# Moving two identity adds off VectorE in a Newton-Schulz inverse on one Trainium2 core

## The chip, the cores and the metric

The kernel runs on one NeuronCore of one Trainium2 chip. The engines are named as in the profile: PE is TensorE (its weight loads are listed apart, as PEld), DVE is VectorE, ACT is ScalarE, POOL is GpSimd, and SP only issues transfers. The metric is the time of one execution on the device, in microseconds (us); lower is better. Three runs of the kernel before gave 4357.38, 4357.41 and 4357.73 us, median 4357.41.

## The reference

The input is a batch of 64 images with 16 channels of 128 x 128 in float32. Four layers follow, each adding to its input a function of the group-normalised input (8 groups of 2 channels). The change lies in the first layer, in which every channel is taken as a 128 x 128 matrix and five steps of Newton-Schulz iteration towards its inverse are made:

```
def _L0_conv_ref(W, num_iters):
    absW = jnp.abs(W)
    norm1 = jnp.max(jnp.sum(absW, axis=-2), axis=-1)
    norminf = jnp.max(jnp.sum(absW, axis=-1), axis=-1)
    scale = (norm1 * norminf)[..., None, None]
    X = jnp.swapaxes(W, -1, -2) / scale
    two_I = 2.0 * jnp.eye(n, dtype=W.dtype)
    for _ in range(num_iters):
        X = jnp.matmul(X, two_I - jnp.matmul(W, X))
    return X

x = x + _L0_conv_ref(_gn(x), 5)
x = x + _L1_conv_ref(_gn(x), ...)   # int8-quantised 3x3 convolution
x = x + _L2_conv_ref(_gn(x), ...)   # 5-tap diagonal convolution
x = x + _L3_conv_ref(_gn(x), ...)   # circular 3x3 convolution
```

## The kernel before

The program has two stages, one after the other. The first does layer 0 for the 64 images and writes the result to a scratch array in memory; it fills the first 2.3 thousandths of a second or so. The second does the three convolutions; the change does not touch it.

**The arithmetic of the first stage.** With E = I - WX the five steps are a polynomial in powers of E. The kernel forms U = E squared, then U squared, U cubed and the sixth power of U, and puts the rest together as a product of short sums. Each power needs one matrix product for each of the 16 channels. The channels go in four quads: quad q is four channels, whose four 128 x 128 products fill one PSUM bank of 512 columns, `banks[q]`. Products in order for an image i: `square_e` (L857), `square_u` (L865), `cube_u` (L872), `e_times_x` (L881), `sixth_u` (L890), `four_terms` (L898, product K), `all_terms` (L907, product P) and `last_product` (L916). For image i+1 the transposes (L818) and the Gram products (`grams`, L832) stand between them, and a few tiny products serve the group norm: `mean` (L798), `var` (L805), `norm_transpose` (L840) and `norm_broadcast` (L845).

**The two identity adds.** After `four_terms` DVE reads K from the bank and writes P3 = K + I (`one_k`, L556). `all_terms` multiplies P3 by the sum S. DVE reads the product and writes P2 = P + I (`one_p`, L563), and `last_product` multiplies P2 by the start value X. DVE then adds that to the image (`final`, L629). I is `idt` read again for each of the four channels.

**Who does what beside PE.** ACT copies products out of PSUM (`copy_out`, L439), scales the Gram products (`first_y`, L429), copies transposes (`transposed`, L446), takes absolute distances for a later quantisation (`distance`, L414), takes square roots (L407) and writes the normalised image i+2 into W (`normalise`, L457, eight instructions). POOL adds powers (`sum12`, `sum123`), adds I to the sixth power (`one_u6`, L352), forms E (`first_e`, L336) and does the small arithmetic of the group norms (`squares`, `add_eps`, `deviation`). DVE also does statistics (L525), row and column sums (L596, L618), the norm product (`scale`, L582 to L589) and `reach` (L638).

**What sets the order.** Nothing schedules: each engine's list is written out by hand in its own `step(i, h, slot)`, and every engine works through its list strictly in that order. Engines meet only at counting semaphores (`wait_ge`, `then_inc`). Three of them matter here. `c_ready` counts finished `scale` calls; `mean(0, n)` on PE waits for `c_ready` to be n, so in step i `mean(0, i+2)` waits for `scale(i+1)`, which DVE does in the same step after the fourth `first_v` (L603). `w_done` counts finished `normalise` calls; `transposes(n, 0, 1)` on PE waits for it. `k1_new` and `p_sb` say that P3 and P2 are written. The tiles P1, P2, P3 and S are single; W and YX have two buffers and X four.

Of the kernel before, what the change touches and what calls it, by code (L numbers as in the profile page):

```python
# [19 lines left out]
H = 128  # L20
C = 16
G = 8
# [19 lines left out]
def conv_net(nc, x, ident, gmat, gsel, w1, w1h, w2, w2h, w3, w3h, scale_w, bias, x1d, out):  # L42
# [39 lines left out]
    with keep:  # L82
# [3 lines left out]
        def sem(name):  # L86
            return keep.enter_context(nc.semaphore(name))
# [47 lines left out]
        with mem:  # L135
            def sb(name, shape, dt=f32):
                return mem.enter_context(nc.sbuf_tensor(name, shape, dt))
# [5 lines left out]
            P2 = sb("P2", [H, C, H])  # L143
            P3 = sb("P3", [H, C, H])
            S = sb("S", [H, C, H])
            AD = sb("AD", [H, G, CPG * H])
            nm1 = sb("nm1", [H, G])
            st0 = sb("st0", [H, G, 6])
# [51 lines left out]
            u3_ps, u3_sb = sem("u3_ps"), sem("u3_sb")  # L200
            u6_ps, u6_sb = sem("u6_ps"), sem("u6_sb")
            h_new = sem("h_new")
            k_ps = sem("k_ps")
            p_ps, p_sb = sem("p_ps"), sem("p_sb")
            a_new, s_new, q_new, r_new, k1_new = sem("a_new"), sem("s_new"), sem("q_new"), sem("r_new"), sem("k1_new")
            k4_ps = sem("k4_ps")
            out_ps = sem("out_ps")
            abs_dev = sem("abs_dev")
            reached = sem("reached")
            neg_mean = sem("neg_mean")  # L210
# [25 lines left out]
            with nc.Block() as block:  # L236
# [32 lines left out]
                def _(pool):  # L269
# [29 lines left out]
                    def add_eps(k, n):  # L299
                        pool.wait_ge(var_raw[k], n + 1)  # L300
                        nc.gpsimd.tensor_scalar(ve[k][:, :], ve[k][:, :], EPS, None, ALU.add).then_inc(var_sb[k], 1)
# [30 lines left out]
                    def first_e(n, odd, q):  # L332

                        pool.wait_ge(y0_ready, QUADS * n + q + 1)
                        e = quad(YX[odd], q)[:, :, 0:H]
                        nc.gpsimd.tensor_tensor(e, eyes, e, ALU.subtract).then_inc(a_new, 1)  # L336
# [12 lines left out]
                    def one_u6(i, q):  # L349

                        pool.wait_ge(u6_sb, QUADS * i + q + 1)
                        nc.gpsimd.tensor_tensor(quad(P2, q), quad(P2, q), eyes, ALU.add).then_inc(r_new, 1)  # L352

                    def step(i, h, slot):

                        odd = slot % 2
                        prep, post, ahead = known(i + 1), known(i - 1), known(i + 2)
                        for q in range(QUADS):
                            sum12(i, q)
                        if post:  # L360
                            squares(1, i - 1)
                        for q in range(QUADS):
                            sum123(i, q)
                        for q in range(QUADS):
                            one_u6(i, q)
                        if ahead:
                            squares(0, i + 2)
                        if post:
                            add_eps(1, i - 1)
                        if prep:  # L370
                            first_e(i + 1, 1 - odd, 0)
                        if ahead:
                            add_eps(0, i + 2)
                        if post:
                            deviation(1, i - 1)
                        if prep:
                            first_e(i + 1, 1 - odd, 1)
                        if ahead:
                            deviation(0, i + 2)
                        if prep:  # L380
                            first_e(i + 1, 1 - odd, 2)
                            first_e(i + 1, 1 - odd, 3)
                        if 4 <= i < 4 + len(PADS):
                            zero_pads(i - 4)

# [18 lines left out]
                def _(act):  # L404
                    def sqrt(k, n):
                        act.wait_ge(var_sb[k], n + 1)
                        nc.scalar.activation(sd[k][:, :], ve[k][:, :], ACT.Sqrt).then_inc(sqrt_done[k], 1)  # L407
# [55 lines left out]
                    def step(i, h, slot):  # L463
                        odd, before = slot % 2, (slot - 1) % SLOTS
                        prep, post, ahead = known(i + 1), known(i - 1), known(i + 2)
                        for q in range(QUADS):
                            copy_out(i, q, P1, u_ps, u_sb)
                            if prep and q in (1, 2):
                                transposed(i + 1, 1 - odd, q - 1)
                        for q in range(QUADS):  # L470
                            copy_out(i, q, P2, u2_ps, u2_sb)
                            if prep and q in (0, 1):
                                transposed(i + 1, 1 - odd, q + 2)
                        for q in range(QUADS):
                            copy_out(i, q, P3, u3_ps, u3_sb)
                        if post:
                            for g in range(G):
                                distance(i - 1, before, g)
                        for q in range(QUADS):
                            copy_out(i, q, P2, u6_ps, u6_sb, s_new)  # L480
                        if prep:
                            first_y(i + 1, 1 - odd, 0, 0, 4)
                            first_y(i + 1, 1 - odd, 1, 0, 4)
                        if post:
                            sqrt(1, i - 1)
                        if ahead:
                            sqrt(0, i + 2)
                        if prep:
                            first_y(i + 1, 1 - odd, 2, 0, 4)
                            first_y(i + 1, 1 - odd, 3, 0, 4)  # L490
                        if ahead:
                            for g in range(G):
                                normalise(i + 2, (slot + 2) % SLOTS, g)

                    act.wait_ge(const_loaded, 16 * 5)
                    sqrt(0, 0)
                    for g in range(G):
                        normalise(0, 0, g)
# [20 lines left out]
                def _(dve):  # L519
# [26 lines left out]
                    def inverse(k, n):  # L546
                        dve.wait_ge(sqrt_done[k], n + 1)
                        nc.vector.reciprocal(ra[k][:, :], sd[k][:, :]).then_inc(inv_new[k], 1)

                    eyes = idt[:, :].unsqueeze(1).broadcast_to([H, 4, H])  # L550

                    def one_k(i, q):

                        dve.wait_ge(k_ps, QUADS * i + q + 1)
                        dve.wait_ge(q_new, QUADS * i + q + 1)
                        nc.vector.tensor_tensor(P3[:, 4 * q:4 * q + 4, :],  # L556
                                                banks[q][:, :].rearrange("p (m w) -> p m w", m=4), eyes,
                                                ALU.add).then_inc(k1_new, 1)

                    def one_p(i, q):  # L560

                        dve.wait_ge(p_ps, QUADS * i + q + 1)
                        nc.vector.tensor_tensor(P2[:, 4 * q:4 * q + 4, :],  # L563
                                                banks[q][:, :].rearrange("p (m w) -> p m w", m=4), eyes,
                                                ALU.add).then_inc(p_sb, 1)

                    def norms(n):

# [66 lines left out]
                    def reach(n):  # L635

                        dve.wait_ge(abs_dev, n + 1)
                        nc.vector.tensor_reduce(dev1[:, n, :], AD[:, :, :], AX.X, ALU.max).then_inc(reached, 1)  # L638

# [9 lines left out]
                    def step(i, h, slot):  # L649
# [31 lines left out]
                            var_sum(1, i - 1)  # L681
                        if ahead:
                            mean_sum(0, m)
                        if post:
                            reach(i - 1)
                        for q in range(QUADS):
                            one_k(i, q)
                        if post:
                            inverse(1, i - 1)
                        if ahead:  # L690
                            var_sum(0, m)
                        one_p(i, 0)
                        one_p(i, 1)
                        if ahead:
                            inverse(0, m)
                        one_p(i, 2)
                        one_p(i, 3)
                        for q in range(QUADS):
                            final(i, odd, slot, q)

# [89 lines left out]
                def _(pe):  # L790
# [110 lines left out]

                    def all_terms(i, q):

                        pe.wait_ge(k1_new, QUADS * i + q + 1)
                        pe.wait_ge(q_new, QUADS * i + q + 1)
                        for m in range(4):
                            ins = nc.tensor.matmul(bank(q)[:, m, :], P3[:, 4 * q + m, :], S[:, 4 * q + m, :],  # L907
                                                   start=True, stop=True)
                        ins.then_inc(p_ps, 1)

                    def last_product(i, odd, q):
# [8 lines left out]
                    def step(i, h, slot):  # L920
# [21 lines left out]
                                var(1, i - 1)  # L942
                        for q in range(QUADS):
                            sixth_u(i, q)
                            if ahead and q == 2:
                                mean(0, i + 2)
                        if prep:
                            grams(i + 1, 0, 2)
# [10 lines left out]

                    pe.wait_ge(const_loaded, 16 * 5)  # L960
                    pe.wait_ge(ones_set, 3)
                    mean(0, 0)
                    var(0, 0)
                    transposes(0, 0, 4)
# [465 lines left out]
```

## Time and profile before

| what | us |
|---|---|
| median of three runs | 4357.41 |
| time of the profiled execution | 4357.38 |
| its span in the trace | 4355.6 |
| PE busy | 4244.7 |
| PE weight load busy | 3163.8 |
| DVE busy | 3424.2 |
| ACT busy | 1977.6 |
| POOL busy | 2119.1 |

The span is what the trace covers, 1.8 us shorter than the execution's own time. "Busy" is the time in which an instruction of that engine runs. Consecutive PE instructions overlap in the profile, because the end of each is modelled with its way through the array; so what one of them costs in a row of many is the distance between starts, not its duration. A float32 product of a 128 x 128 matrix is listed as two matmul records, so a quad is eight records.

### The profile page before, as it was taken

Reading aid. Unit: us, or ns where it says so; the run is one execution under the profiler, and the core shown is the slowest. Engines: PE = TensorE matmul, PEld = TensorE weight load, DVE = VectorE, ACT = ScalarE, POOL = GpSimd, SP = SyncE. Lnnn points to the kernel's source line nnn. Section 1 sums busy time; section 2 is a strip of 40 time slices with the busy share of each in tenths; the row PEclk is TensorE's granted clock in tenths of the full one; section 3 lists DMA queues with packets and bytes.
Section 4 is the critical chain, followed back from the end, with each engine's and each line's share of the span. In section 5 each row is a group of like instructions: output and inputs, shape, how many; then the busy total and the mean of one; then the engine's idle time right before and its main releaser. Section 6 shows DMA issues by size and latency. Waiting matters only on the chain. (4 is left out here: it accounts for less than half of the span.)

```text
span 4355.6 us, 79072 instructions
## 1 busy us (share of the span) xinstructions
PE 4244.7 (97%) x29385; PEld 3163.8 (73%) x29385; DVE 3424.2 (79%) x7391; ACT 1977.6 (45%) x4039; POOL 2119.1 (49%) x2893
## 2 busy tenths in 40 slices
PE   6999999999999999999995999999999999999998
PEld 6999999999999999999993444444444444444443
DVE  5888888888888887888876788787878778787874
ACT  4666666666666666666662222222222222222221
POOL 4678666666666666666661322222222222223221
PEclk9999999999999999999997999999999999999999
DMA  1211122211111122211212555555555555555553
GB/s 59 68 60 59 59 62 66 60 59 59 59 59 59 59 61 67 59 59 59 64 46 67 122 136 135 138 137 139 135 131 135 134 139 135 142 135 132 135 133 86
DMA packets 333644, 404.11 MB, mean 93 GB/s; under 512 B 23088, under 2 KB 286032, under 8 KB 316880
## 3 DMA queue, kind: packets, MB, share of 16 engines
q1 hardware_dynamic: 308688, 334.25, 30.2%
q10 hardware_dynamic: 24576, 64.79, 5.6%
q8 instruction: 238, 3.90, 0.4%
q14 instruction: 142, 1.16, 0.1%
HBM read 135.22 MB, written 134.22 MB: 62 GB/s over the span
## 5 line engine op out<-in xcount | busy, mean ns | idle before, releaser
L1323 PE MATMUL bank<-xn,wt 128*128 128x512 f16 (+1 forms) x6912 | 1661.9, 381 | 28.1 <-DVE xn L1179 17.4
L1323 PEld LDWEIGHTS bank<-xn,wt 128*128 128x128 f16 (+1 forms) x6912 | 672.9, 100 | 812.9 <-issue 21.6
L1095 POOL TENSOR_TENSOR xn<-F,xn 128x512 f16<-128x512 f32 x512 | 541.6, 1090 | 1462.2 <-ACT xn L1133 1462.2
L439 ACT ACTIVATE P<-bank 128x512 f32<-128x512 f32 x1024 | 611.1, 597 | 370.1 <-PE bank L890 163.8
L1197 DVE SCALAR_TENSOR_TENSOR x<-bank,wu,x 128x512 f32<-128x512 f32 x512 | 382.4, 747 | 313.8 <-PE bank L1330 306.6
L1330 PE MATMUL bank<-xh,wth 96*128 96x512 f16 (+1 forms) x1792 | 515.4, 380 | 11.7 <-DMA xh<-xn 11.6
L1133 ACT ACTIVATE xn<-F 128x2048 f16<-128x2048 f32 x128 | 244.9, 1913 | 601.6 <-DVE F L1253 601.6
L341 POOL TENSOR_TENSOR S<-P 128x512 f32<-128x512 f32 x256 | 322.8, 1271 | 399.9 <-ACT P L439 392.9
L1208 DVE BATCH_NORM_STATS2 bs<-x 128x6 f32<-128x512 f32 x512 | 355.6, 695 | 17.7
L525 DVE BATCH_NORM_STATS2 st<-X 128x6 f32<-128x256 f32 x1024 | 351.4, 410 | 10.0 <-DMA X<-in_x 9.6
L352 POOL TENSOR_TENSOR P<-P,idt 128x512 f32<-128x512 f32 x256 | 318.1, 1272 | 80.1 <-ACT P L439 80.1
L1330 PEld LDWEIGHTS bank<-xh,wth 96*128 96x128 f16 (+1 forms) x1792 | 174.2, 97 | 232.7 <-DMA xh<-xn 15.8
L457 ACT ACTIVATE W<-X,nb,r 128x256 f32<-128x256 f32 x512 | 260.0, 591 | 182.3 <-POOL nb L324 182.3
L336 POOL TENSOR_TENSOR YX<-idt,YX 128x512 f32<-128x512 f32 x256 | 323.5, 1274 | 15.0 <-ACT YX L429 15.0
L347 POOL TENSOR_TENSOR S<-S,P 128x512 f32<-128x512 f32 x256 | 318.1, 1275 | 0.1
L1138 ACT ACTIVATE sd<-ve 128x1 f32<-128x1 f32 x128 | 26.1, 204 | 612.7 <-DVE ve L1234 606.8
L563 DVE TENSOR_TENSOR P<-bank,idt 128x512 f32<-128x512 f32 x256 | 177.0, 692 | 160.3 <-PE bank L907 154.5
L429 ACT ACTIVATE YX<-bank,cs 128x128 f32<-128x128 f32 x1024 | 278.9, 384 | 30.9 <-PE bank L832 26.6
L629 DVE SCALAR_TENSOR_TENSOR X<-bank,cout,X 128x128 f32<-128x128 f32 x1024 | 270.5, 345 | 13.0 <-PE bank L916 13.0
L857 PE MATMUL bank<-YX 128*128 128x128 f32 x2048 | 262.1, 277 | 0.0
L603 DVE TENSOR_TENSOR YX<-bank,YX 128x512 f32<-128x512 f32 x256 | 177.1, 692 | 107.9 <-PE bank L881 107.9
L872 PE MATMUL bank<-P 128*128 128x128 f32 x2048 | 260.1, 277 | 0.0
(126 smaller groups left out, 7375.0 us busy)
## 6 DMA issues: line engine op xcount, KB each, us to landing
X<-in_x SPq DMA_DIRECT2D x64, 1024.0 KB, 4.8
x_scratch<-X SPq DMA_DIRECT2D x64, 1024.0 KB, 6.4
x<-x_scratch SPq DMA_DIRECT2D x64, 1024.0 KB, 8.8
out<-x SPq DMA_DIRECT2D x64, 1024.0 KB, 4.0
xh<-xn SPq DMA_DIRECT2D x384, 131.8 KB, 4.5
xh<-xn ACTq DMA_DIRECT2D x384, 131.8 KB, 5.4
xh<-xn SPq DMA_DIRECT2D x192, 65.9 KB, 3.2
xh<-xn ACTq DMA_DIRECT2D x192, 65.9 KB, 2.6
```

What stands on the lines that cost most here:

```text
L336: nc.gpsimd.tensor_tensor(e, eyes, e, ALU.subtract).then_inc(a_new, 1)
L341: nc.gpsimd.tensor_tensor(quad(S, q), quad(P1, q), quad(P2, q), ALU.add).then_inc(s_new, 1)
L347: nc.gpsimd.tensor_tensor(quad(S, q), quad(S, q), quad(P3, q), ALU.add).then_inc(q_new, 1)
L352: nc.gpsimd.tensor_tensor(quad(P2, q), quad(P2, q), eyes, ALU.add).then_inc(r_new, 1)
L429: ins = nc.scalar.activation(YX[odd][:, mat, 0:H], bank[:, m * H:(m + 1) * H], ACT.Copy, scale=cs[odd][:, mat:mat + 1])
L439: nc.scalar.activation(into[:, 4 * q:4 * q + 4, :], banks[q][:, :].rearrange("p (m w) -> p m w", m=4), ACT.Copy).then_inc(sb, 1)
L525: ins = nc.vector.bn_stats((st0, st1)[k][:, g, :], group_of(X[slot], g))
L1095: ins = nc.gpsimd.tensor_tensor(padded(xn[l][odd], 1)[:, a + 1:a + 5, L:L + H], F[l][:, a:a + 4, :], padded(xn[l][odd], 0)[:, a + 1:a + 5, ...
L1197: nc.vector.scalar_tensor_tensor(out=dst, in0=bank, scalar=wtop[l]["u"][:, 0:1], in1=xs[l][odd][:, a:b, :], op0=ALU.mult, op1=ALU.add).the ...
L1208: nc.vector.bn_stats(bst_[l][:, u, :], xs[l][odd][:, 4 * u:4 * u + 4, :]).then_inc(gchain[l], 1)
L1323: nc.tensor.matmul(bank, wt[l][:, a, k, :], v, start=(k == a == b == 0), stop=False)
L1330: ins = nc.tensor.matmul(bank, wth[l][:, a, :], v, start=False, stop=(a, b) == products[-1])
```

## The change

The two adds of I leave DVE. For K, ACT copies the bank to P3 (`copy_out`, with the new semaphore `k_sb`) and POOL adds I in place (new `one_k`). For P, PE itself adds I in the bank: a matrix product of a bfloat16 identity `eye` with itself, repeated over 512 columns, opens the accumulation, and the four products of `all_terms` add to it; ACT then copies the bank to P2. `eye` is written once by ACT at the start and PE waits for it once. Around this the lists of ACT, POOL, DVE and PE are put in another order.

```diff
--- before.py
+++ after.py
@@ -143,6 +143,7 @@
             P2 = sb("P2", [H, C, H])
             P3 = sb("P3", [H, C, H])
             S = sb("S", [H, C, H])
+            eye = sb("eye", [H, H], bf16)
             AD = sb("AD", [H, G, CPG * H])
             nm1 = sb("nm1", [H, G])
             st0 = sb("st0", [H, G, 6])
@@ -200,11 +201,12 @@
             u3_ps, u3_sb = sem("u3_ps"), sem("u3_sb")
             u6_ps, u6_sb = sem("u6_ps"), sem("u6_sb")
             h_new = sem("h_new")
-            k_ps = sem("k_ps")
+            k_ps, k_sb = sem("k_ps"), sem("k_sb")
             p_ps, p_sb = sem("p_ps"), sem("p_sb")
             a_new, s_new, q_new, r_new, k1_new = sem("a_new"), sem("s_new"), sem("q_new"), sem("r_new"), sem("k1_new")
             k4_ps = sem("k4_ps")
             out_ps = sem("out_ps")
+            eye_set = sem("eye_set")
             abs_dev = sem("abs_dev")
             reached = sem("reached")
             neg_mean = sem("neg_mean")
@@ -351,6 +353,11 @@
                         pool.wait_ge(u6_sb, QUADS * i + q + 1)
                         nc.gpsimd.tensor_tensor(quad(P2, q), quad(P2, q), eyes, ALU.add).then_inc(r_new, 1)
 
+                    def one_k(i, q):
+
+                        pool.wait_ge(k_sb, QUADS * i + q + 1)
+                        nc.gpsimd.tensor_tensor(quad(P3, q), quad(P3, q), eyes, ALU.add).then_inc(k1_new, 1)
+
                     def step(i, h, slot):
 
                         odd = slot % 2
@@ -367,19 +374,17 @@
                             squares(0, i + 2)
                         if post:
                             add_eps(1, i - 1)
-                        if prep:
-                            first_e(i + 1, 1 - odd, 0)
-                        if ahead:
-                            add_eps(0, i + 2)
+                        for q in range(QUADS):
+                            one_k(i, q)
+                            if ahead and q == 1:
+                                add_eps(0, i + 2)
                         if post:
                             deviation(1, i - 1)
-                        if prep:
-                            first_e(i + 1, 1 - odd, 1)
                         if ahead:
                             deviation(0, i + 2)
                         if prep:
-                            first_e(i + 1, 1 - odd, 2)
-                            first_e(i + 1, 1 - odd, 3)
+                            for q in range(QUADS):
+                                first_e(i + 1, 1 - odd, q)
                         if 4 <= i < 4 + len(PADS):
                             zero_pads(i - 4)
 
@@ -474,25 +479,35 @@
                         for q in range(QUADS):
                             copy_out(i, q, P3, u3_ps, u3_sb)
                         if post:
-                            for g in range(G):
+                            for g in range(G - 2):
                                 distance(i - 1, before, g)
                         for q in range(QUADS):
                             copy_out(i, q, P2, u6_ps, u6_sb, s_new)
+                        if post:
+                            for g in range(G - 2, G):
+                                distance(i - 1, before, g)
                         if prep:
                             first_y(i + 1, 1 - odd, 0, 0, 4)
-                            first_y(i + 1, 1 - odd, 1, 0, 4)
+                        for q in range(QUADS):
+                            copy_out(i, q, P3, k_ps, k_sb, q_new)
+                            if prep and q == 1:
+                                first_y(i + 1, 1 - odd, 1, 0, 4)
                         if post:
                             sqrt(1, i - 1)
                         if ahead:
                             sqrt(0, i + 2)
                         if prep:
                             first_y(i + 1, 1 - odd, 2, 0, 4)
+                        for q in range(QUADS):
+                            copy_out(i, q, P2, p_ps, p_sb)
+                        if prep:
                             first_y(i + 1, 1 - odd, 3, 0, 4)
                         if ahead:
                             for g in range(G):
                                 normalise(i + 2, (slot + 2) % SLOTS, g)
 
                     act.wait_ge(const_loaded, 16 * 5)
+                    nc.scalar.activation(eye[:, :], idt[:, :], ACT.Copy).then_inc(eye_set, 1)
                     sqrt(0, 0)
                     for g in range(G):
                         normalise(0, 0, g)
@@ -546,23 +561,6 @@
                     def inverse(k, n):
                         dve.wait_ge(sqrt_done[k], n + 1)
                         nc.vector.reciprocal(ra[k][:, :], sd[k][:, :]).then_inc(inv_new[k], 1)
-
-                    eyes = idt[:, :].unsqueeze(1).broadcast_to([H, 4, H])
-
-                    def one_k(i, q):
-
-                        dve.wait_ge(k_ps, QUADS * i + q + 1)
-                        dve.wait_ge(q_new, QUADS * i + q + 1)
-                        nc.vector.tensor_tensor(P3[:, 4 * q:4 * q + 4, :],
-                                                banks[q][:, :].rearrange("p (m w) -> p m w", m=4), eyes,
-                                                ALU.add).then_inc(k1_new, 1)
-
-                    def one_p(i, q):
-
-                        dve.wait_ge(p_ps, QUADS * i + q + 1)
-                        nc.vector.tensor_tensor(P2[:, 4 * q:4 * q + 4, :],
-                                                banks[q][:, :].rearrange("p (m w) -> p m w", m=4), eyes,
-                                                ALU.add).then_inc(p_sb, 1)
 
                     def norms(n):
 
@@ -681,20 +679,13 @@
                             var_sum(1, i - 1)
                         if ahead:
                             mean_sum(0, m)
-                        if post:
-                            reach(i - 1)
-                        for q in range(QUADS):
-                            one_k(i, q)
+                            var_sum(0, m)
                         if post:
                             inverse(1, i - 1)
                         if ahead:
-                            var_sum(0, m)
-                        one_p(i, 0)
-                        one_p(i, 1)
-                        if ahead:
                             inverse(0, m)
-                        one_p(i, 2)
-                        one_p(i, 3)
+                        if post:
+                            reach(i - 1)
                         for q in range(QUADS):
                             final(i, odd, slot, q)
 
@@ -901,11 +892,14 @@
 
                     def all_terms(i, q):
 
+                        pe.wait_ge(k_sb, QUADS * i + q + 1)
+                        nc.tensor.matmul(bank(q), eye[:, :], eye[:, :].unsqueeze(1).broadcast_to([H, 4, H]),
+                                         start=True, stop=False)
                         pe.wait_ge(k1_new, QUADS * i + q + 1)
                         pe.wait_ge(q_new, QUADS * i + q + 1)
                         for m in range(4):
                             ins = nc.tensor.matmul(bank(q)[:, m, :], P3[:, 4 * q + m, :], S[:, 4 * q + m, :],
-                                                   start=True, stop=True)
+                                                   start=False, stop=m == 3)
                         ins.then_inc(p_ps, 1)
 
                     def last_product(i, odd, q):
@@ -942,7 +936,7 @@
                                 var(1, i - 1)
                         for q in range(QUADS):
                             sixth_u(i, q)
-                            if ahead and q == 2:
+                            if ahead and q == 0:
                                 mean(0, i + 2)
                         if prep:
                             grams(i + 1, 0, 2)
@@ -959,6 +953,7 @@
 
                     pe.wait_ge(const_loaded, 16 * 5)
                     pe.wait_ge(ones_set, 3)
+                    pe.wait_ge(eye_set, 1)
                     mean(0, 0)
                     var(0, 0)
                     transposes(0, 0, 4)
```

The line numbers of the changed kernel differ: in the rows below L881 is `sixth_u`, L789 `mean`, L896 the product of `eye`, L901 `all_terms`, L823 `grams`, L434 `first_y`, L444 `copy_out` and L462 `normalise`.

PE in a step of the steady part, at `sixth_u`, before (bank6 holds the group means, st0 the statistics of image i+2, P3 the cube):

```order
L890 MATMUL bank0<-P3 128x128 [waits v_new]
L890 MATMUL bank0<-P3 128x128 x3
L890 MATMUL bank1<-P3 128x128 [waits v_new]
L890 MATMUL bank1<-P3 128x128 x3
L890 MATMUL bank2<-P3 128x128 [waits v_new]
L890 MATMUL bank2<-P3 128x128 x3
L798 MATMUL bank6<-st0,onesm 128x16 [waits c_ready,var_sb0,stats0]
```

The same place after:

```order
L881 MATMUL bank0<-P3 128x128 [waits v_new]
L881 MATMUL bank0<-P3 128x128 x3
L789 MATMUL bank6<-st0,onesm 128x16 [waits c_ready,var_sb0,stats0]
L881 MATMUL bank1<-P3 128x128 [waits v_new]
L881 MATMUL bank1<-P3 128x128 x3
```

The product for the means of image i+2, with its wait for `c_ready`, now stands behind one quad of `sixth_u` and no longer behind three.

PE at `all_terms`, before (W0 is the normalised next image, S the sum of powers, P3 is K + I):

```order
L832 MATMUL bank5<-W0 128x128 x3
L907 MATMUL bank0<-S,P3 128x128 [waits q_new,k1_new]
L907 MATMUL bank0<-S,P3 128x128 x3
L907 MATMUL bank1<-S,P3 128x128 [waits q_new,k1_new]
L907 MATMUL bank1<-S,P3 128x128 x3
```

The same place after:

```order
L823 MATMUL bank5<-W0 128x128 x3
L896 MATMUL bank0<-eye 128x512 [waits k_sb]
L901 MATMUL bank0<-S,P3 128x128 [waits q_new,k1_new]
L901 MATMUL bank0<-S,P3 128x128 x3
L896 MATMUL bank1<-eye 128x512 [waits k_sb]
L901 MATMUL bank1<-S,P3 128x128 [waits q_new,k1_new]
L901 MATMUL bank1<-S,P3 128x128 x3
```

One product of 512 columns now stands ahead of each quad, four in an image.

ACT from the square roots to `normalise`, before (bank4 and bank5 hold Gram products, W0 takes the normalised image i+2):

```order
L407 ACTIVATE sd1<-ve1 128x8 [waits var_sb1]
L407 ACTIVATE sd0<-ve0 128x8 [waits var_sb0]
L429 ACTIVATE YX1<-bank4,cs1 128x128 [waits g_ps]
L429 ACTIVATE YX1<-bank4,cs1 128x128 x3
L429 ACTIVATE YX1<-bank5,cs1 128x128 [waits g_ps]
L429 ACTIVATE YX1<-bank5,cs1 128x128 x3
L457 ACTIVATE W0<-X0,nb0,r0 128x256 [waits g_ps,rows_summed,t_ps,rstd_new0]
```

The same place after:

```order
L412 ACTIVATE sd1<-ve1 128x8 [waits var_sb1]
L412 ACTIVATE sd0<-ve0 128x8 [waits var_sb0]
L434 ACTIVATE YX1<-bank4,cs1 128x128 [waits g_ps]
L434 ACTIVATE YX1<-bank4,cs1 128x128 x3
L444 ACTIVATE P2<-bank0 128x512 [waits p_ps]
L444 ACTIVATE P2<-bank1 128x512 [waits p_ps]
L444 ACTIVATE P2<-bank2 128x512 [waits p_ps]
L444 ACTIVATE P2<-bank3 128x512 [waits p_ps]
L434 ACTIVATE YX1<-bank5,cs1 128x128 [waits g_ps]
L434 ACTIVATE YX1<-bank5,cs1 128x128 x3
L462 ACTIVATE W0<-X0,nb0,r0 128x256 [waits g_ps,rows_summed,t_ps,rstd_new0]
```

Four copies of P and, behind them, the fourth `first_y` now stand ahead of `normalise`.

## Rows read from the trace of the kernel before

**Rows 1.** The page: busy by engine; PE's granted clock in 40 slices.
```profile
PE 4244.7 (97%) x29385; PEld 3163.8 (73%) x29385; DVE 3424.2 (79%) x7391; ACT 1977.6 (45%) x4039; POOL 2119.1 (49%) x2893
...
PEclk9999999999999999999997999999999999999999
```
**Rows 2.** Window of one image: PE, PEld, DVE, ACT, POOL busy; clock; DMA.
```profile
1079.79:1115.23 35.44, 35.44 (x317) 35.27 (x316) 28.72 (x68) 23.36 (x55) 24.30 (x37) 1.00 0.20 61
```
**Rows 3.** Line L596, once an image: durations in ns, first and last start.
```profile
L596 DVE TENSOR_REDUCE absum<-W x12: 2286/2286/2287, 1005.7 to 1395.5; 128x16 f32<-128x2048 f32 x12
```
**Rows 4.** Timeline of PE, one image: start us, us, instructions, xcount.
```profile
1097.50 3.74 PE L898 MATMUL bank<-P 128*128 128x128 f32 x32
1101.07 0.29 PE L805 MATMUL bank<-dq,onesv 128*128 128x16 f32 x2
...
1103.08 3.74 PE L907 MATMUL bank<-S,P 128*128 128x128 f32 x32
1106.65 3.74 PE L916 MATMUL bank<-YX,P 128*128 128x128 f32 x32
1110.23 1.95 PE L857 MATMUL bank<-YX 128*128 128x128 f32 x16
```
**Rows 5.** Timeline of PE in the convolutions: rows of 512 columns in 16 bit.
```profile
2533.42 2.12 PE L1323 MATMUL bank<-xn,wt 128*128 128x512 f16 x9
2535.37 0.81 PE L1330 MATMUL bank<-xh,wth 96*128 96x512 f16 x3
```
**Rows 6.** Timeline of PE's weight loads in the same image.
```profile
1091.80 2.76 PEld L890 LDWEIGHTS bank<-P 128*128 128x128 f32 x24
...
1111.90 0.47 PEld L818 LDWEIGHTS bank<-idt,W 128*128 128x128 f32 x4
```
**Rows 7.** Timeline of DVE in the same image.
```profile
1091.89 0.69 DVE L603 TENSOR_TENSOR YX<-bank,YX 128x512 f32<-128x512 f32 x1 [0.20 <-PE bank L881]
...
1093.19 0.17 DVE L589 TENSOR_SCALAR cout<-cs 128x16 f32<-128x16 f32 x1
...
1106.85 0.69 DVE L563 TENSOR_TENSOR P<-bank,idt 128x512 f32<-128x512 f32 x1 [0.20 <-PE bank L907]
```
**Rows 8.** Timeline of ACT in the same image.
```profile
1087.79 0.60 ACT L439 ACTIVATE P<-bank 128x512 f32<-128x512 f32 x1 [0.30 <-PE bank L872]
1088.28 3.30 ACT L414 ACTIVATE AD<-X,nm 128x256 f32<-128x256 f32 x8
...
1096.86 2.19 ACT L429 ACTIVATE YX<-bank,cs 128x128 f32<-128x128 f32 x8 [0.36 <-PE bank L832]
...
1107.64 4.06 ACT L457 ACTIVATE W<-X,nb,r 128x256 f32<-128x256 f32 x8 [2.87 <-POOL nb L324]
```
**Rows 9.** Timeline at the start: hand-overs from ACT and DVE.
```profile
25.63 2.84 DVE L618 TENSOR_REDUCE absum<-YX 128x4 f32<-128x512 f32 x4
28.59 0.10 PEld L840 LDWEIGHTS bank<-idt,absum 128*32 128x32 f32 x1 [1.77 <-issue]
...
43.83 4.06 ACT L457 ACTIVATE W<-X,nb,r 128x256 f32<-128x256 f32 x8 [2.01 <-POOL nb L324]
47.94 0.72 PEld L818 LDWEIGHTS bank<-idt,W 128*128 128x128 f32 x4 [3.77 <-ACT W L457]
```
**Rows 10.** Windows of PE behind the two idle times of rows 9: busy, clock.
```profile
28.62:30.69 2.07, 2.07 (x17) 1.00 0.00 0
47.94:50.56 2.62, 2.62 (x13) 0.50 0.03 6
```
**Rows 11.** Timeline of POOL in the same image.
```profile
1093.68 4.97 POOL L352 TENSOR_TENSOR P<-P,idt 128x512 f32<-128x512 f32 x4 [1.26 <-ACT P L439]
...
1099.85 0.24 POOL L301 TENSOR_SCALAR ve<-ve 128x8 f32<-128x8 f32 x1
...
1105.95 0.20 POOL L309 TENSOR_TENSOR rb<-ra 128x8 f32<-128x8 f32 x1 [1.26 <-DVE ra L548]
...
1107.36 0.24 POOL L324 TENSOR_SCALAR nb<-nb 128x8 f32<-128x8 f32 x1
```

## Prediction

> **What bounds the kernel now.** Start with the page's busy times [rows 1]: PE runs 97% of the span, DVE 79%, ACT and POOL about half. That is an average over two stages, so the second view is a window one image long from the middle of the first stage [rows 2]. There PE is busy for 35.44 of 35.44 us at full granted clock, while DVE has 6.7 us free, ACT 12.1 and POOL 11.1. Because the ends of PE's instructions are modelled, "busy" alone does not prove that nothing more would fit; the starts do. The once-an-image line L596 starts at 1005.7 and for the twelfth time at 1395.5 [rows 3], so an image takes 389.8 / 11 = 35.44 us. In the timeline of PE [rows 4] `all_terms` (32 records) starts at 1103.08 and `last_product` at 1106.65: 3.57 us, or 0.892 for a quad of eight records and 0.1115 for a record. `last_product` also takes 3.58, and `four_terms` 3.57 (1097.50 to 1101.07). The distance is the same whatever DVE and ACT do beside it, and no PE row of this image carries an idle time. PE issues without a hole and sets the pace. Two things follow. Work taken off DVE buys nothing while PE is full; work put on PE, and every wait that PE meets, is paid in full, once an image.
>
> **The eye products.** The change adds four products of 512 columns to PE's list for each of the 64 images. The first stage has none such. The nearest rows are those of the convolutions, 512 columns in 16-bit types [rows 5]: nine from 2533.42 to 2535.37, 1.95 / 9 = 0.217 us each, each with its own weights, whose load is hidden. So an image costs 4 x 0.217 = 0.87 and the stage 64 x 0.87 = 55.6 us. From below, one record of rows 4 is 0.11 (28 us in all); from above, 512 columns as four float32 records are 0.45 (114 us). A gain is excluded, for these products fill no hole. I take 0.217: same width and type size. A page speaks for less: the Trainium skill ("TensorE: Matmul & The Clock Gate", section "Back-to-back issue gap") states that in a sustained stream a product of 512 columns takes about 131 ns, not the 216 of an isolated one. By that the term would be an estimated 34 us and the total 22 lower. The convolutions, a dense stream, show 217 here.
>
> **The wait that `mean` meets.** `mean(0, i+2)` moves from behind the third quad of `sixth_u` to behind the first. It waits for `c_ready`, which DVE gives at the end of `scale(i+1)`, the last of four small instructions behind the fourth `first_v`. In the trace the weight loads of `sixth_u` begin at 1091.80 [rows 6]; one quad later, at 1092.69, that of the moved `mean` would be due. The last instruction of `scale` starts at 1093.19 and takes 0.17 [rows 7], so it ends at 1093.36. In its old place, two quads later, the wait is long met. `first_v` itself starts 0.20 after PE's last `e_times_x` quad (1091.89, [rows 7]), so DVE follows PE here and its lighter load later in the step does not bring `scale` forward. With a hand-over of 0.05 (ACT to PE: 43.83 + 4.06 = 47.89, load at 47.94) to 0.12 (DVE to PE: 28.47 to 28.59) [rows 9] PE is held until 1093.41 to 1093.48: 0.72 to 0.79, I take 0.75. It falls in the 62 steps that have an image i+2: 46.5 us. Behind `mean` on PE stand the other three quads of `sixth_u` and everything else; nobody gives the time back.
>
> **The wait that `transposes` meets.** Follow ACT from the last quad of `all_terms`; call its start T. Before, T is 1106.65 - 0.89 = 1105.76, and the load of the first transposes of the next step is at 1111.90 [rows 6], T + 6.14; the way between (five quads and the two first ones of `square_e`) is unchanged. Now ACT must first copy P. The fourth copy can start when the bank is done, T + 1.09 (as `one_p` of DVE does, at 1106.85, [rows 7]). The next ACT instruction follows a copy after 0.49 (1087.79 to 1088.28), four of `first_y` take 1.03 (eight with 2.19, the last one 0.38 long: 0.258 apart), and the eight of `normalise` take 4.06 [rows 8]. That gives T + 1.09 + 0.49 + 1.03 + 4.06 = T + 6.67, and with the hand-over of 0.05 the transposes' load at T + 6.72: 0.58 late. Before, `normalise` began at 1107.64, T + 1.88, and was over 0.20 before its need: this slack was all there was. Ends: 0.55 to 0.69 (the copy holding ACT for its whole 0.60). 62 x 0.58 = 36.0 us. Behind it PE's whole next step is shifted. ACT's first copies of U then start later too, but find PE later by about as much.
>
> **What stays hidden.** Count from `four_terms`' start F (1097.50). ACT: u6 copies over at F - 1.0, two `distance` (0.4 each), `first_y` quad 0, then copies of K: at F + 1.1 and 2.0, `first_y` quad 1, then 3.5 and 4.0. POOL: `one_u6`, `squares` and `add_eps` are over at 1100.09, F + 2.6 [rows 11]; four adds of 1.24 and one `add_eps` bring P3's last quad to F + 7.8. PE wants the quads at F + 5.8, 6.9, 8.0 and 9.1: about 1.2 to spare. `deviation(1)` and `deviation(0)` (six instructions take 1.65, [rows 11]; four about 1.1) end at F + 10.6, before ACT wants them for `normalise` at F + 11.7. The four `first_e`, now at the end, give the first quad at F + 11.8; `square_e` needs it at F + 13.6. Take POOL's margin away and each 0.1 us an image costs 6. DVE loses eight instructions of 0.69; `reach` moves behind the reciprocals and fits the hole before `final`. The transfer that waits for it starts some 6 us later, still 15 before its image is read. The ACT table loads (one more) and the eye copy fall into the first 9 us, when all wait for the first image. Each at nothing.
>
> **The sum.** 55.6 + 46.5 + 36.0 = 138.1, on the profiled execution's own 4357.38: 4495.5. The median of the three runs is 4357.41, so the same holds for it. An image then takes 35.44 + 0.87 + 0.75 + 0.58 = 37.64 us. With the narrow ends (eye 54 to 59, waits 45 to 49 and 34 to 43) 4490 to 4508; with both ends of the eye 4464 to 4563.
>
> **Rivals.** (a) Only the eye products cost; both waits are met in time, because DVE and ACT run ahead in a way I missed: 4357.4 + 55.6 = 4413. For it: DVE and ACT get no more than 80% full. Against: both chains start from a PE product and are 0.2 us behind it. 8%. (b) One of the waits comes and the other does not: 4449 or 4459. 8%. (c) POOL is the late one: P3 misses PE by, say, 0.5 us beyond the two waits, 64 x 0.5 = 32: 4527. For it: POOL gets 5 us more, in a row with the sixth power's adds; against: the margin of 1.2. It decides from 1.2 us of delay on. 9%. (d) The short holes lower PE's granted clock. At the start the rows show both: behind an idle of 1.77 the clock stays at 1.00, behind 3.77 it is 0.50 for 2.6 us [rows 9, 10]. If each of the 124 holes cost 1.3 us like that, 161 us more: 4657. Holes of 0.6 to 0.75 are shorter than the harmless one. 3%. The Trainium skill (same page, section "A second HAM failure mode: psum-queue depth-cycling") tells of small pauses between groups that make the clock swing; that is this case. (e) Not slower: DVE no longer reads PSUM for 5.5 us an image. If this reading is what stretches PE's records from 0.1067 (256 columns at 2.4 GHz) to 0.1115, all 304 records of an image gain 1.5 us, 93 in the stage, and with neither wait the time is 4357 - 93 + 56 = 4320. It decides once the gain passes 0.87 an image. Against: ACT takes over the reading, and the distance between quads is 0.89 with and without DVE in PSUM. 2%. (f) The change of places does nothing because the lists are not what binds: excluded by the rows on order, where the waits stand behind other work.
>
> **How the numbers follow.** The forecast, all three terms, gets 70%: 4495. The time on record is that of this case. The range 4452 to 4530 holds it, half of (b), and (c); it leaves out (a), (d), (e) and an eye near either of its far ends together with short waits. Runs before spread by 0.35 us, so 0.2% (9 us) is a safe bound of what can be told from no change. Slower by more: all but (e) and a little for what I did not see, 95%. Within: 2%. Faster: 3%.
>
> **What would show it.** In a window from the middle of the first stage: L596's successor every 37.6 us; PE rows of 128x512 bf16, four an image, 0.217 from start to next start; on PE's weight load an idle of 0.7 to 0.8 before the `onesm` load, released by DVE's `cout`, and one of 0.5 to 0.7 before the `idt` transposes, released by ACT's W; granted clock 1.00; no wait before `all_terms` or `last_product`; an unchanged second stage. I am wrong on the structure if either idle is missing, if PE waits for P3 or P2, or if the distance of the float32 quads is no longer 0.89.

## The result and the profile after

The changed kernel takes 4491.88 us (median of four runs, 4490.99 to 4495.48) against 4357.57 for the kernel before beside it. The ratio is 1.0308, 95% interval 1.0291 to 1.0326: slower by 3.1%. The forecast was 4495, the range 4452 to 4530.

The page of the changed kernel, in its parts on engines and granted clock:

```profile
PE 4329.9 (96%) x29641; PEld 3216.4 (72%) x29641; DVE 3112.0 (69%) x6879; ACT 2235.6 (50%) x4553; POOL 2433.8 (54%) x3149
...
PEclk9999999999999999999999799999999999999999
```

Beside [rows 1], DVE has lost 312 us of work and 512 instructions, ACT has gained 258 us and POOL 315; PE has gained 256 records. The clock is as before. A window one image long and the once-an-image line (L596 before, L594 now: durations in ns, first and last start):

```profile
1060.00:1097.56 37.56, 36.75 (x322) 36.08 (x321) 23.84 (x59) 27.36 (x63) 29.23 (x42) 1.00 0.20 58
...
L594 DVE TENSOR_REDUCE absum<-W x10: 2285/2286/2289, 1025.9 to 1363.9; 128x16 f32<-128x2048 f32 x10
```

An image takes (1363.9 - 1025.9) / 9 = 37.56 us, 2.12 more than by [rows 3]; PE, which was busy for all of the image in [rows 2], now has 0.8 us of holes in it. Where the 2.12 lie is read from the starts in PE's timeline: first the last Gram products, the eyes and `all_terms`, then `last_product` and the next step. The PEld and DVE rows that belong to the two holes stand at the end:

```profile
1088.88 2.03 PE L823 MATMUL bank<-W 128*128 128x128 f32 x16
1090.75 0.38 PE L896 MATMUL bank<-eye 128*128 128x512 bf16 x1
1090.96 1.05 PE L901 MATMUL bank<-S,P 128*128 128x128 f32 x8
1091.85 0.38 PE L896 MATMUL bank<-eye 128*128 128x512 bf16 x1
...
1095.17 3.74 PE L910 MATMUL bank<-YX,P 128*128 128x128 f32 x32
1098.75 1.95 PE L848 MATMUL bank<-YX 128*128 128x128 f32 x16
1100.96 0.66 PE L809 MATMUL bank<-idt,W 128*128 128x128 f32 x4 [0.27 <-ACT W L462]
1101.46 1.06 PE L848 MATMUL bank<-YX 128*128 128x128 f32 x8
...
1108.13 1.06 PE L863 MATMUL bank<-P 128*128 128x128 f32 x8
...
1113.35 2.94 PE L872 MATMUL bank<-YX 128*128 128x128 f32 x24
1116.13 0.29 PE L796 MATMUL bank<-dq,onesv 128*128 128x16 f32 x2
1116.28 1.14 PE L881 MATMUL bank<-P 128*128 128x128 f32 x8
1117.96 0.37 PE L789 MATMUL bank<-st,onesm 128*128 128x16 f32 x2 [0.55 <-DVE cout L587]
1118.17 2.92 PE L881 MATMUL bank<-P 128*128 128x128 f32 x24
...
1122.72 2.51 PE L889 MATMUL bank<-P 128*128 128x128 f32 x21
...
1098.64 1.87 PEld L848 LDWEIGHTS bank<-YX 128*128 128x128 f32 x16
...
1117.64 0.17 DVE L587 TENSOR_SCALAR cout<-cs 128x16 f32<-128x16 f32 x1
...
1117.93 0.30 PEld L789 LDWEIGHTS bank<-st,onesm 128*128 128x128 f32 x2 [0.71 <-issue]
```

Of the kernel before, one start is needed beside [rows 4], that of `cube_u`:

```profile
1119.12 1.06 PE L872 MATMUL bank<-P 128*128 128x128 f32 x8
```

- From the first eye to `last_product`: 1095.17 - 1090.75 = 4.42, before 3.57 [rows 4]. The four eyes cost 0.85, 0.213 each. No idle stands before any L901 of this image: P3 is in time.
- From the first `square_e` quads to `cube_u` (which starts at 1108.13): 9.38, in the kernel before 1119.12 - 1110.23 = 8.89. The transposes' wait for ACT's W costs 0.49.
- From the second `e_times_x` quad to `four_terms`: 1122.72 - 1113.35 = 9.37, before 1097.50 - 1088.91 = 8.59 (the row of 1088.91 is shown under the last experiment). The wait of `mean` for DVE's `cout` costs 0.78. The weight load's own row names no releaser ("issue"), but it starts 0.12 after `cout` ends (1117.64 + 0.17 = 1117.81), and the product's row names DVE.

0.85 + 0.49 + 0.78 = 2.12, the whole difference. The idle in brackets is smaller than the cost, since in a full stream weight loads and products overlap and an idle is counted only from the modelled end of the one before. The costs are therefore taken between starts, across the hole. Over the stage, 64 x 0.85 + 62 x (0.49 + 0.78) = 133.1 of the 134.3 us between the medians.

The chain behind the transposes' wait, in ACT's and PE's rows (fourth copy of P, fourth `first_y`, `normalise`; then the weight load of the transposes):

```profile
1095.37 0.60 ACT L444 ACTIVATE P<-bank 128x512 f32<-128x512 f32 x1 [0.51 <-PE bank L901]
1095.87 1.14 ACT L434 ACTIVATE YX<-bank,cs 128x128 f32<-128x128 f32 x4
1096.87 4.04 ACT L462 ACTIVATE W<-X,nb,r 128x256 f32<-128x256 f32 x8
...
1100.96 0.42 PEld L809 LDWEIGHTS bank<-idt,W 128*128 128x128 f32 x4 [0.46 <-ACT W L462]
```

Before, `normalise` stood directly behind POOL's nb [rows 8]; now it stands without idle behind `first_y`, which stands behind a copy that waited for PE.

### The profile page after: what moved, and what is told of

It reads as the page before. It is cut to its first block and busy times, and to the rows that moved or that the text cites. A ratio compares the mean times of both kernels' runs of the same rounds, so it can differ in the third digit from the quotient of the medians.

```text
span 4490.5 us, 79842 instructions
## 1 busy us (share of the span) xinstructions
PE 4329.9 (96%) x29641; PEld 3216.4 (72%) x29641; DVE 3112.0 (69%) x6879; ACT 2235.6 (50%) x4553; POOL 2433.8 (54%) x3149
## 5 line engine op out<-in xcount | busy, mean ns | idle before, releaser
L444 ACT ACTIVATE P<-bank 128x512 f32<-128x512 f32 x1536 | 904.3, 599 | 627.1 <-PE bank L881 263.9
L354 POOL TENSOR_TENSOR P<-P,idt 128x512 f32<-128x512 f32 x256 | 320.7, 1274 | 118.9 <-ACT P L444 118.9
L359 POOL TENSOR_TENSOR P<-P,idt 128x512 f32<-128x512 f32 x256 | 320.0, 1271 | 0.1
L434 ACT ACTIVATE YX<-bank,cs 128x128 f32<-128x128 f32 x1024 | 290.0, 370 | 7.5 <-DVE cout L587 5.8
L901 PEld LDWEIGHTS bank<-S,P 128*128 128x128 f32 x2048 | 268.6, 191 | 10.8 <-POOL P L359 1.3
L901 PE MATMUL bank<-S,P 128*128 128x128 f32 x2048 | 270.3, 275 | 0.2 <-POOL P L359 0.2
L462 ACT ACTIVATE W<-X,nb,r 128x256 f32<-128x256 f32 x512 | 258.8, 609 | 4.0 <-POOL nb L326 4.0
```

The costliest lines, as they stand in the source:

```text
L359: nc.gpsimd.tensor_tensor(quad(P3, q), quad(P3, q), eyes, ALU.add).then_inc(k1_new, 1)
L444: nc.scalar.activation(into[:, 4 * q:4 * q + 4, :], banks[q][:, :].rearrange("p (m w) -> p m w", m=4), ACT.Copy).then_inc(sb, 1)
```

## The experiments

All are compared with the kernel before on the same chip, whose medians were 4358.22 us in the first four and 4358.65 in the last four.

**Undo the move of `mean`.**

```diff
                             sixth_u(i, q)
-                            if ahead and q == 0:
+                            if ahead and q == 2:
                                 mean(0, i + 2)
```

> The changed kernel with one edit undone: mean(0, i+2) stands again behind the third quad of sixth_u. Theory (three separate terms: eye products, the wait of mean for c_ready, the wait of the transposes for w_done): the idle before the onesm weight load goes, the image takes 37.56 - 0.78 = 36.78 us, the time falls by 62 x 0.78 = 48 to 4444 us, and the wait before the transposes stays at 0.49. Rival (the two waits share one cause, a PE that is ahead of the others; taking one away only moves the hole to the other): the transposes' wait grows by what the mean's wait loses and the time stays near 4492.

Measured: 4441.95 us, ratio 1.0192 (1.0177 to 1.0207). An image takes 36.78 us by the once-an-image line. The waits on PE's weight loads from 1000 to 1400 us are of one kind only (us in total, times, longest):

```profile
PEld bank L809 <- ACT W L462: 5.0, 11, 0.5
```

50 us came back, 0.78 an image, and the other wait did not grow: 5.0 us in 11 times, 0.45 each, against 4.6 in 10 in the changed kernel. The two holes do not share a cause.

**Put `first_y` ahead of the copies of P.**

```diff
                             first_y(i + 1, 1 - odd, 2, 0, 4)
+                            first_y(i + 1, 1 - odd, 3, 0, 4)
                         for q in range(QUADS):
                             copy_out(i, q, P2, p_ps, p_sb)
-                        if prep:
-                            first_y(i + 1, 1 - odd, 3, 0, 4)
```

> The changed kernel with ACT's fourth first_y put ahead of the four copies of P. Theory: normalise starts 1.0 us earlier, the transposes' wait of 0.49 goes, the image takes 37.56 - 0.49 = 37.07 us and the time falls by 62 x 0.49 = 30 to 4462 us, while mean's wait stays 0.78. Rival (the wait is set by POOL's deviation, which gives r and nb, not by ACT): normalise starts no earlier than POOL's nb and the time stays at 4492; second rival: the first copy of P becomes late by 0.4 and PE waits before last_product.

Measured: 4461.84 us, ratio 1.0239 (1.0223 to 1.0254). 30 us came back, as expected; PE has no wait for W from 1000 to 1400 us, and none before `last_product`. ACT's order set this wait, not POOL.

**Both.** The two diffs together.

> The changed kernel with both edits: mean back in its old place, fourth first_y ahead of the copies of P. Theory: the terms add, only the eye products are left, 64 x 0.85 = 54 us over before: 4357.5 + 54 = 4412 us, PE full, 36.29 us an image. Rival (terms overlap): less than the sum of both gains, 4425 to 4445 us.

Measured: 4413.39 us, ratio 1.0125 (1.0108 to 1.0142). The gains add: 50 + 30 = 80 by the two edits singly, 78.5 by both, and the runs of the changed kernel alone spread by 4.5. In its window PE is full again, though DVE is at 66%:

```profile
1000.00:1036.30 36.30, 36.30 (x322) 35.98 (x321) 23.86 (x59) 27.38 (x63) 29.17 (x42) 1.00 0.19 59
```

What is left over before, 55 us, is what 256 eye products cost at the 0.213 of the trace (54.5).

**The move of `mean` alone, in the kernel before.** The opposite edit (`q == 2` becomes `q == 0`), nothing else.

> The kernel before with one edit alone: mean(0, i+2) behind the first quad of sixth_u. Theory: the wait for c_ready comes from PE's own e_times_x by way of DVE's first_v and scale, whatever else DVE does; 62 x 0.78 = 48 us, 4406 us, 36.22 us an image. Rival (in the changed kernel the wait came from the other moves): no change, 4357.5 us.

Measured: 4408.12 us, ratio 1.0114 (1.0099 to 1.0129), 36.22 us an image. 50 us: the wait needs nothing of the rest of the change. PE's timeline shows the same hole:

```profile
1007.54 1.14 PE L890 MATMUL bank<-P 128*128 128x128 f32 x8
1009.22 0.37 PE L798 MATMUL bank<-st,onesm 128*128 128x16 f32 x2 [0.54 <-DVE cout L589]
```

**The eye twice.** In the kernel with both edits (the mended kernel, below), the product stands twice in each quad, the first one closed with `stop=True`.

```diff
+                        nc.tensor.matmul(bank(q), eye[:, :], eye[:, :].unsqueeze(1).broadcast_to([H, 4, H]),
+                                         start=True, stop=True)
                         nc.tensor.matmul(bank(q), eye[:, :], eye[:, :].unsqueeze(1).broadcast_to([H, 4, H]),
                                          start=True, stop=False)
```

> The kernel with both waits mended (mean in its old place, fourth first_y ahead of the copies of P), in which the product of the eye is issued twice for each quad; the second overwrites the first, so the sum is the same. Theory: a bfloat16 product of 512 columns costs PE 0.213 us, 256 more of them cost 54.5 us: 4413 + 55 = 4468 us, 37.15 us an image. Rival from the Trainium skill (TensorE: Matmul & The Clock Gate, Back-to-back issue gap: about 131 ns each in a sustained stream): 256 x 0.131 = 34 us, 4447 us.

Measured: 4468.31 us, ratio 1.0253 (1.0239 to 1.0267). 256 more products cost 4468.31 - 4413.39 = 54.9 us, 0.215 each. The rival's 131 ns does not hold here; the other figure in that section of the Trainium skill ("TensorE: Matmul & The Clock Gate", "Back-to-back issue gap"), about 216 ns for a product of 512 columns by itself, does, though these stand in a full stream.

**The eye in float32.** `idt` in place of `eye` in the product of the mended kernel.

```diff
-                        nc.tensor.matmul(bank(q), eye[:, :], eye[:, :].unsqueeze(1).broadcast_to([H, 4, H]),
+                        nc.tensor.matmul(bank(q), idt[:, :], idt[:, :].unsqueeze(1).broadcast_to([H, 4, H]),
```

> The same mended kernel with the float32 identity in place of the bfloat16 one in the eye product. The prediction bounded the eye from above by 0.45 us (four float32 records of 0.1115). Theory by that bound: 256 x (0.45 - 0.213) = 61 us more, 4474 us. Rival: a float32 product of 128 columns is two records, so 512 columns are eight, 0.89 us each; 256 x (0.89 - 0.213) = 173 us more, 4587 us.

Measured: 4577.60 us, ratio 1.0503 (1.0488 to 1.0517): 164.2 us more than with the bfloat16 eye, 0.64 for each product. PE's timeline:

```profile
1010.15 1.02 PE L895 MATMUL bank<-idt 128*128 128x512 f32 x2
1011.01 1.05 PE L900 MATMUL bank<-S,P 128*128 128x128 f32 x8
```

Two records, not four and not eight, and 0.86 us from start to next start, four times the bfloat16 product. The bound of 0.45 in the prediction was too low for this type; the rival's 0.89 was near. Two records of 512 columns take 0.86, eight of 128 take 0.89, so for the same 512 columns of float32 the small records, with four sets of weights, come out only 0.03 longer.

**The K half alone.** The mended kernel without the eye products and without ACT's copies of P; P + I is on DVE as before.

```diff
-                        pe.wait_ge(k_sb, QUADS * i + q + 1)
-                        nc.tensor.matmul(bank(q), eye[:, :], eye[:, :].unsqueeze(1).broadcast_to([H, 4, H]),
-                                         start=True, stop=False)
...
-                                                   start=False, stop=m == 3)
+                                                   start=True, stop=True)
...
-                        for q in range(QUADS):
-                            copy_out(i, q, P2, p_ps, p_sb)
...
+                        for q in range(QUADS):
+                            one_p(i, q)
```

> Only the K half of the change, both waits mended: ACT copies K, POOL adds I; P + I stays on DVE reading PSUM as before, no eye product and no copy of P by ACT. Theory: PE's list is that of before and it meets no wait, so 2.8 us an image less on DVE are worth nothing: 4357.5 us, 35.44 us an image. Rival (DVE reading PSUM stretches PE's float32 records): some 0.3 to 0.8 us an image, 4310 to 4340 us. Second rival (the K path over ACT and POOL is late for all_terms): slower, an idle before all_terms released by POOL.

Measured: 4360.15 us (4357.30 to 4363.63), ratio 1.0004 (0.9995 to 1.0013): no difference that can be told. DVE does 2.5 us less in an image, ACT and POOL more, and PE is as full as in [rows 2]:

```profile
1000.00:1035.44 35.44, 35.44 (x318) 35.27 (x317) 26.21 (x63) 25.08 (x58) 29.13 (x42) 1.00 0.20 60
```

Lighter DVE is worth nothing, and ACT and POOL, which together need longer for K + I than DVE did, cost nothing. It also speaks against the rival by which DVE's reads of PSUM stretch PE's records. K is read from PSUM by ACT instead, though: what less reading by all engines together would do was not tried.

**A version that gains.** As PE's list is all that counts, the next question is which of its rows take longer than they need. In the kernel before `norm_broadcast` does, the product of a 32 x 32 diagonal with ones (weight loads on the first rows, products on the last):

```profile
1087.48 0.97 PEld L881 LDWEIGHTS bank<-YX 128*128 128x128 f32 x8
1088.57 0.29 PEld L845 LDWEIGHTS bank<-ndiag,ones 32*128 32x128 f32 x2
...
1087.59 1.06 PE L881 MATMUL bank<-YX 128*128 128x128 f32 x8
1088.57 0.40 PE L845 MATMUL bank<-ndiag,ones 32*128 32x32 f32 x2
1088.91 2.94 PE L881 MATMUL bank<-YX 128*128 128x128 f32 x24
```

One quad after 1087.59 is 1088.48, the next begins at 1088.91: 0.43 for two tiny records, against 0.14 for those of `mean` and `var`. In both full streams a weight load starts 0.11 ahead of its product; here both start at 1088.57. The experiment starts from the kernel before and pads the diagonal with 96 rows of zeros, written once by POOL at the start:

```diff
-            ndiag = sb("ndiag", [2 * C, 2 * C])
+            ndiag = sb("ndiag", [H, 2 * C])
...
-                        nc.tensor.matmul(banks[6][:, 2 * H:2 * H + 2 * C], ones[0:2 * C, :], ndiag[:, :],
+                        nc.tensor.matmul(banks[6][:, 2 * H:2 * H + 2 * C], ones[:, :], ndiag[:, :],
```

> The kernel before with one change of its own: norm_broadcast multiplies 128 rows (the diagonal tile padded with 96 rows of zeros) in place of 32. In the trace of before the two records of norm_broadcast and the way back into the quads take about 0.53 us (1088.48 to 1088.91 and 0.10 more), while the 128-row products of 16 columns (mean, var) take 0.22. Theory: the short weight tile costs the difference because its load is not hidden behind the row of products, and PE is full: 64 x 0.3 = 19 us less, 4338 us. Rival (the 0.43 is the wait for DVE's ndiag or the price of 32 columns): no change, 4357.5 us.

Measured: 4340.38 us (4338.72 to 4341.51), ratio 0.9958 (0.9945 to 0.9970): a gain of 0.4%, small, but the interval lies clear of 1, and the only median here below that of the kernel before. By its once-an-image line (998.9 to 1385.4 in 11 images) an image takes 35.14 us, 0.30 less.

```profile
1010.72 0.30 PEld L847 LDWEIGHTS bank<-ndiag,ones 128*128 128x128 f32 x2
...
1010.83 0.31 PE L847 MATMUL bank<-ndiag,ones 128*128 128x32 f32 x2
1010.97 2.92 PE L883 MATMUL bank<-YX 128*128 128x128 f32 x24
```

0.14 from start to next start, and the load is again 0.11 ahead. The columns are still 32 and DVE's part is the same, so it was the 32 rows. Weights and moving operand were widened together, so which of the two costs the time stays open, and so does why the load of 32 rows isn't hidden behind a product of 128 rows.

## Why the prediction was right

- **What bounds.** That PE's list is all that counts held in every run: edits of the other engines that PE did not wait for gave nothing (K half alone, 1.0004), and each that touched PE's list showed in full.
- **The eye products.** Taken at 0.217 each, 55.6 us; measured 0.213 in the trace, 55.2 us (4413.39 - 4358.22) with both waits mended, and 0.215 when doubled. The row of another stage with the same width and type size was the right one to take. The far ends were poorly drawn: the upper one supposed four float32 records, and a float32 eye costs 0.86. It did not touch the result, as the eye is bfloat16.
- **The wait of `mean`.** Taken at 0.75, 46.5 us; measured 0.78, and 50 us in both directions, undone in the changed kernel and done alone in the one before. The step named the right releaser, `scale` behind the fourth `first_v`.
- **The wait of the transposes.** Taken at 0.58, 36.0 us; measured 0.49 and 30 us, below the stated ends of 0.55 to 0.69. This is the term that was mis-sized. ACT's chain was right to 0.04. With T = 1094.28, which is 0.89 before `last_product`: fourth copy at T + 1.09, `normalise` over at T + 6.63 instead of 6.67, load at T + 6.68 instead of 6.72. The error was in counting the delay of the weight load as the cost. The load is about 0.54 late, but the first product then starts with it (both at 1100.96) and not 0.11 behind, as in the stream (load 1098.64, product 1098.75). The product is thus 0.43 late; the four transposes then take 0.50 to the next start instead of 0.44, and between starts 0.49 remain. At the hole of `mean` the same way of counting happened to come out: a load 0.79 late, a cost of 0.78.
- **What was to stay hidden.** P3 was in time in the steady part: POOL's last add of I to K ended at 1090.29 + 2.50 = 1092.79, and the weight load that wants it starts at 1094.07, 1.3 to spare (1.2 said). The eye product stands ahead of the wait for it.
- **The sum.** 138.1 forecast, 134.3 measured. By the costs in the trace the mis-sized term gives 5.6 less than forecast and the other two together 0.7 more (`mean` 1.9 more, the eyes 1.2 less); by the runs it is 6.0 less and 3.0 more. So part of the closeness is that the errors offset each other.
- **The rivals.** (a) and (b) fell with the first trace: both waits are there. (c) shows only in 1.3 us at the ends of the stage. (d): from 200 to 2250 us the granted clock is 1.00, with a hole of 0.5 and one of 0.8 in each image, so the swing of which the Trainium skill's section on psum-queue depth-cycling tells ("TensorE: Matmul & The Clock Gate") is not seen with holes of this size. (e) did not show: the K half alone gains nothing, and in the changed kernel a float32 quad still takes 0.89 (1090.96 to 1091.85).

## What to carry to other kernels

When one engine issues without a hole, price a change only by what it adds to that engine's list and by each wait that it puts there; the work taken off the others is worth nothing, however busy they look. When a step with a wait is moved forward on that engine, look up when its releaser is due, not whether it was late where it stood: here 0.2 us and one quad of slack were all there was. Gains are then found in the rows of the full engine that take longer than their like.

## What was not expected of the hardware

- A float32 product over only 32 rows costs 0.43 us between 128-row neighbours, one over 128 rows 0.14, with the same 32 columns; its weight load starts with the product and not 0.11 ahead. Padding with zeros gave 0.30 us an image.
- A float32 product of 512 columns is two records and takes 0.86 us, against 0.213 to 0.217 in 16 bits; eight records of 128 columns take 0.89.
- After a hole the first product follows its weight load more closely than in the stream: by 0.00 (transposes) and 0.03 (`mean`) instead of 0.11. At the transposes a load that is 0.54 late costs the stream 0.49.
